# Attention scores by short matmuls, count blocks of 16 on both sides of the messages, and index lists fetched at landing, in a four-layer graph network

## Chip, core and metric

The kernel runs on one core of one Trainium2 chip. The metric is the device time of one execution in microseconds. A time "before" is the median of three runs.

## What is computed

Four graph layers run one after another over the same graph of N = 6250 nodes and E = 106250 edges (sorted by destination), 128 features each. Every layer ends in `x = _layernorm(x + layer(x))`. Only the first, a graph attention layer, is touched:

```python
xt = x @ W
r = rel_emb[edge_type] @ W_r
a1, a2, a3 = jnp.split(a, 3)
att = jax.nn.leaky_relu(xt[src] @ a1 + r @ a2 + xt[dst] @ a3, negative_slope=0.2)
att = att - att.max()
att_exp = jnp.exp(att)
att_sum = jax.ops.segment_sum(att_exp, dst, num_segments=n)
msg = (att_exp / (att_sum[dst] + 1e-10))[:, None] * xt[src]
out = jax.ops.segment_sum(msg, dst, num_segments=n)
```

So an edge's score is a sum of three numbers: one of its source node, one of its type (64 types), one of its destination node. The second layer (two GIN convolutions), the third (two RGCN convolutions) and the fourth (basis decomposition) follow.

## The kernel before

Edges lie in NCH = 832 chunks of P = 128 (one edge per partition). A half turn takes G = 16 chunks, a turn T two halves (k = 0, 1), and there are NB = 26 turns, so 52 halves, in each of the six passes (GAT, GIN1, GIN2, RGCN1, RGCN2, BASIS). Four chunks (a quad) share a window of W = 40 destination nodes, whose first node is in `base_i`.

The GAT pass, one half:

- SyncE (SP) copies 16 columns of source numbers into `idx[k]` (L574), once `chunk_done` says that the half that used `idx[k]` before is through.
- GpSimd (POOL) issues 16 indirect DMAs (L708), one per chunk: 128 rows of 129 floats of `table0` go to `msgs[k]`. A row holds x and, in column 128, the source's part of the score (`pcol`).
- VectorE (DVE) makes the one-hots of the destinations (L1694) and of the types (L1695), multiplies them with the destination parts `H` (L1703) and the type parts (L1706) and sums each row of 105 numbers up (L1711): `s_q`, the part of the score without the source.
- DVE adds the previous half's sums to `acc` (`add_group`, L1441 and L1446, after `chunk_done`), then, once the gathers have landed, the source's part (L1727, L1729) and takes the maximum, which TensorE (PE) spreads over the partitions in two small matmuls (L947, L949). ScalarE (ACT) takes the exponentials (L783, L784). Where the running maximum rose, it also rescales all of `acc` (L792). DVE multiplies the one-hots with them (L1747, L1748) and signals `weights_ready`.
- PE multiplies messages by weights (L963, 16 chunks, each as two passes over float32) and sums the weights (L975), then signals `chunk_done`.

Beside this the same loop builds, for the later GIN layer, a matrix of link counts ("links"): for each of 4 quads u of a turn, PE runs 4 chunks of 4 matmuls of 128x490 (`make_links`, L932) out of one-hots that DVE makes (`make_low` L1413 for the low bits of the source, `make_pos` L1421 for the rest, in a ring of two buffers, so that a chunk's buffer is free again two chunks later). ACT copies the four banks of a finished quad out and stores them (L771, L774), and PE may start the next quad once they are `cleared`.

The order within a half is written out by hand on each engine. On PE: links of quad 2k, chunks 0 and 1; the two small matmuls of the maximum; then messages of 4 chunks; links 2, 3; messages of 8 chunks; links 0, 1 of quad 2k+1; messages of 4 chunks; links 2, 3; the sums of the weights. In 12 of the halves (k = 0) there is also a `node` step of 512 nodes that are complete (L1141, L1144, L1160 on PE, L1787 to L1668 on DVE), and in the half after it a `node_end` step (L1822 to L1831 on DVE).

Before the first half there is a setup: windows' first nodes from `dst_q` (L1232 on), `pcol` by 49 matmuls (L905) and its DMA into column 128 of `table0` (L749), and `H`, the destinations' parts, by 13 matmuls of 512 columns (L910) with a copy by ACT each (L753). The program also has a branch for inputs whose windows are too wide (`needed > 0`), which this input doesn't take.

Of the kernel before, what the change touches and what calls it, by code (L numbers as in the profile page):

```python
# [26 lines left out]
P = 128  # L27
D = 128
# [52 lines left out]
def build(nc, N, E, x_rows, xT, src_pt, dst_pt, dst_q, et64_pt, et8_pt, et8_flat, mats, bias, avec, relT, tw0, tw1,  # L81
# [33 lines left out]
    with ctx:  # L115
# [11 lines left out]
        links = dram("links", [NB * SQ, P, COLS], BF16)  # L127
        h_parts = dram("h_parts", [P, TILES, 3 * D], BF16)
# [67 lines left out]
        ex = sb("ex", [P, 2, G])  # L196
# [11 lines left out]
        oh = work[:, 0:G * W].rearrange("p (g w) -> p g w", g=G)  # L208
# [3 lines left out]
        GAT_PARTS = G * W + G * LG  # L212
        assert GAT_PARTS + 4 * TURN <= WORK

# [67 lines left out]
        one_hot = [bank[4 + j][:, 0:8 * W].rearrange("p (g w) -> p g w", g=8) for j in range(2)]  # L282
        gat_hot = [oh[:, j * 8:(j + 1) * 8, :] for j in range(2)]
# [56 lines left out]
        parts_back = [sem(f"parts_back{i}") for i in range(PIECES)]  # L340
# [4 lines left out]
        acc_zeroed = sem("acc_zeroed")  # L345
        tw_loaded = sem("tw_loaded")
# [3 lines left out]
        spread_q = work[0:QP, 4 * QUAD * P:4 * QUAD * P + 3 * QP]  # L350
        block = ctx.enter_context(nc.Block())
# [156 lines left out]
        def step_at(p, e, name):  # L508
# [5 lines left out]
            ["iota", "pidx", "ident", "ones", "set1", "set2", "set3", "set4", "iota_p", "in_set_p", "zero_p", "pad", "qmin", "qcl", "qmsk", "qmax", "qspan", "qwide", "twice", "twice_in", "twice_max", "wide0", "wide1", "vv", "v3b", "u2b",  # L514
             "diag", "diagw"] + [f"need{j}" for j in range(NT)] +
            ["spans", "wide", "late", "later", "flag", "far", "keepf", "base_keep", "flag_i", "c64", "pcol", "base_i", "base_f", "rel", "neg1", "neg2", "neg3", "neg4",
# [3 lines left out]
        SETUP = {p: (9 if p == GAT else 5) for p in range(6)}  # L520
        CHAIN = {GAT: 2 * 13, RGCN1: 4, RGCN2: 4, BASIS: 4}
# [6 lines left out]
        def _(sp):  # L528
# [4 lines left out]
            sp.dma_start(relT_sb, relT).then_inc(head_loaded, 16)  # L533
            for k in range(4):
                cols = slice(XT[k] * P, XT[k + 1] * P)
                sp.dma_start(X[:, cols], xT[:, cols]).then_inc(x_loaded[k], 16)
# [6 lines left out]
            for p in range(6):  # L543
# [26 lines left out]
                def turn(T, t, _, middle=None, links=True):  # L570
                    for k in range(2):

                        sp.wait_ge(s["chunk_done", k], t)
                        sp.dma_start(idx[k][:], rows[:, bass.ds(T * (2 * G) + k * G, G)]).then_inc(idx_ready[k], 16)  # L574
                        if middle and k:
                            middle(0)
# [1315 lines left out]
```

## Time and profile before

| what | value |
|---|---|
| runs before | 6075.48 us median of 3 (6064.16 to 6079.3) |
| the profiled execution's own time | 6063.83 us |
| its span, first to last instruction | 6062.0 us |
| busy: PE, DVE, ACT, POOL | 3689.4, 2233.0, 525.1, 4040.2 us |
| mean granted clock of TensorE | 0.643 |

The profile is of one execution. "Busy" is the time in which an engine worked on at least one instruction. A row of a timeline gives the start and the length of an instruction (or of several alike that follow one another), its line, what it writes and reads, and in brackets the idle time before it and what ended it. The granted clock is 1.00 at 2.4 GHz and 0.50 at 1.2 GHz. Rows that follow are from this execution, whose own time is 11.7 us below the median of the runs.

### The profile page before, as it was taken

What the parts mean: (1) busy time and instruction counts of PE and PEld (TensorE: products, weight loads), DVE (VectorE), ACT (ScalarE), POOL (GpSimd) and SP (SyncE); (2) the same over time, 40 slices, a digit from 0 to 9 for tenths busy, and PEclk for the clock granted to TensorE, in tenths of its full rate; (3) what the DMA queues carried; (4) which work ended last, traced back from release to release, by engine and by line L of the source; (5) the groups of instructions that cost most, each with busy time, mean ns of one, the idle gap of its engine ahead of it and who ended that gap; (6) DMA issues with size and microseconds to landing.
All of it is one profiled execution on the core that took longest, in us unless ns stands there. A gap on an engine that the chain in (4) does not pass through costs nothing. (4 is left out here: it accounts for less than half of the span.)

```text
span 6062.0 us, 73765 instructions
## 1 busy us (share of the span) xinstructions
PE 3689.4 (61%) x21633; PEld 2809.1 (46%) x21634; DVE 2233.0 (37%) x6244; ACT 525.1 (9%) x909; POOL 4040.2 (67%) x4168
## 2 busy tenths in 40 slices
PE   5776776777799968897354555534444443444444
PEld 3343343343588867776333433333333333333333
DVE  5566666566534346665111111211111112221221
ACT  2222122222100000001000000000000000000000
POOL 4655655565477755554777777677777767777776
PEclk7666666676689989999555555655555555555555
DMA  4222222222366656665222222222222222222221
GB/s 103 74 76 76 75 78 71 70 81 77 100 165 167 170 147 169 171 173 156 53 81 76 71 80 80 91 52 56 56 57 56 56 51 52 57 56 56 56 57 51
DMA packets 441812, 530.82 MB, mean 88 GB/s; under 512 B 131664, under 2 KB 356435, under 8 KB 441675
## 3 DMA queue, kind: packets, MB, share of 16 engines
q0 software_dynamic: 133920, 276.53, 18.2%
q1 hardware_dynamic: 229323, 130.58, 8.3%
q10 hardware_dynamic: 78432, 122.26, 5.7%
q14 instruction: 97, 0.79, 0.0%
q8 instruction: 40, 0.66, 0.0%
HBM read 405.95 MB, written 124.17 MB: 87 GB/s over the span
## 5 line engine op out<-in xcount | busy, mean ns | idle before, releaser
L708 POOL DMA_INDIRECT msgs<-table_rel,idx x1664 | 1575.0, 947 | 572.8 <-issue 572.5
L963 PE MATMUL bank<-wo,msgs 128*128 128x40 f32 x4992 | 1076.9, 393 | 1150.2 <-DMA msgs<-table_rel,idx 803.6
L963 PEld LDWEIGHTS bank<-wo,msgs 128*128 128x128 f32 x4992 | 1041.9, 309 | 1260.3 <-DMA msgs<-table_rel,idx 709.5
L708 POOL DMA_INDIRECT msgs<-table,idx x832 | 880.7, 1059 | 678.7 <-DMA idx<-src_i 381.2
L708 POOL DMA_INDIRECT msgs<-table_gin,idx x832 | 791.2, 951 | 478.6 <-issue 291.6
L708 POOL DMA_INDIRECT msgs<-table_basis,idx x832 | 788.7, 948 | 271.5 <-issue 270.0
L932 PE MATMUL bank<-late,link_third 128*128 128x490 bf16 x1664 | 641.5, 558 | 253.6 <-DVE late L1421 175.6
L961 PE MATMUL bank<-wo,msgs 128*128 128x80 f32 x1664 | 403.7, 429 | 545.8 <-DMA msgs<-table_basis,idx 375.5
L1446 DVE TENSOR_TENSOR acc<-acc,bank 128x40 f32 x624 | 122.8, 197 | 1487.0 <-PE bank L963 1438.9
L961 PEld LDWEIGHTS bank<-wo,msgs 128*128 128x128 f32 x1664 | 367.8, 329 | 582.3 <-DMA msgs<-table_basis,idx 348.2
L1005 PE MATMUL bank<-msgs,xs 128*128 128x160 bf16 x5148 | 460.4, 257 | 65.4 <-DMA msgs<-links 33.8
L932 PEld LDWEIGHTS bank<-late,link_third 128*128 128x128 bf16 x1664 | 221.4, 143 | 558.8 <-issue 339.7
L1005 PEld LDWEIGHTS bank<-msgs,xs 128*128 128x128 bf16 x5148 | 431.7, 110 | 88.2 <-issue 48.1
L1421 DVE TENSOR_SCALAR late<-late 128x1960 bf16<-128x1960 f16 x416 | 307.6, 751 | 282.7 <-PE bank L932 282.2
L1444 DVE TENSOR_TENSOR acc<-acc,bank 128x80 f32 x208 | 49.6, 239 | 708.2 <-PE bank L961 685.9
L771 ACT ACTIVATE wo<-bank 128x490 bf16<-128x490 f32 x416 | 217.9, 576 | 724.1 <-PE bank L932 666.6
L987 PE MATMUL bank<-wo,msgs 128*128 128x40 f32 x1664 | 208.5, 284 | 22.6 <-DMA msgs<-table_gin,idx 22.3
L987 PEld LDWEIGHTS bank<-wo,msgs 128*128 128x128 f32 x1664 | 201.7, 195 | 36.4 <-DMA msgs<-table_gin,idx 24.9
L1005 PE MATMUL bank<-link_third,xs 128*128 128x160 bf16 x2496 | 190.9, 233 | 18.3 <-DMA link_third<-links 18.3
L1005 PEld LDWEIGHTS bank<-link_third,xs 128*128 128x128 bf16 x2496 | 176.8, 98 | 26.7 <-issue 26.7
L839 ACT ACTIVATE work<-bank,b_sb 128x512 f32<-128x512 f32 (+2 forms) x26 | 17.2, 662 | 1668.7 <-PE bank L1156 1017.5
L1751 DVE TENSOR_TENSOR bank<-bank,rel 128x320 f32<-128x320 f32 x312 | 140.3, 495 | 42.6 <-DVE acc L1444 8.3
(231 smaller groups left out, 3297.4 us busy)
## 6 DMA issues: line engine op xcount, KB each, us to landing
links<-wo ACTq DMA_DIRECT2D x208, 245.0 KB, 2.2
msgs<-links SPq DMA_DIRECT2D x156, 320.0 KB
link_third<-links SPq DMA_DIRECT2D x104, 320.0 KB
msgs<-table_rel,idx POOLq DMA_INDIRECT x1664
table_rel<-stage ACTq DMA_DIRECT2D x50, 512.0 KB, 3.0
table_rel<-late ACTq DMA_DIRECT2D x48, 512.0 KB, 3.2
msgs<-links SPq DMA_DIRECT2D x52, 360.0 KB
msgs<-table,idx POOLq DMA_INDIRECT x832
```

The costliest lines, as they stand in the source:

```text
L708: pool.indirect_dma_start(out=msgs[k][:, c, 0:width], out_offset=None, in_=tables[p], in_offset=bass.IndirectOffsetOnAxis(ap=idx[k][:, c:c ...
L771: nc.scalar.activation(link_out[h][:, FOURTHS[i] - first:FOURTHS[i + 1] - first], bank[BUILD[i]][:, 0:n], ACT.Copy).then_inc(cleared, 1)
L839: nc.scalar.activation(part(2, n), bank[2][:, 0:n], ACT.Identity, bias=bcol("bias1" if p == RGCN2 else "h_bias")).then_inc(a, 1)
L932: m = pe.matmul(bank[BUILD[n]][:, 0:FOURTHS[n + 1] - FOURTHS[n]], low_hot[u % 2][:, c, :], pos_ring[i % 2][:, FOURTHS[n]:FOURTHS[n + 1]], ...
L961: m = pe.matmul(o.rearrange("p (a w) -> p a w", a=2), msgs[k][:, c, 0:D], wo[k][:, :, c, :], **st)
L963: m = pe.matmul(o[:, 0:W], msgs[k][:, c, 0:D], wo[k][:, 0, c, :], **st)
L987: m = pe.matmul(bank[k][:, q * W:(q + 1) * W], msgs[k][:, c, 0:D], wo[k][:, 0, c, :], start=c % QUAD == 0, stop=c % QUAD == QUAD - 1)
L1005: m = pe.matmul(out_, xs[:, n, k, :], link_in[i % 3][:, :, (n - TP[i]) * W:(n - TP[i] + 1) * W], start=n + k == 0, stop=n == TILES - 1 and ...
L1421: vec.tensor_scalar(pos_ring[i % 2], count_row, pos[:, at:at + 1], None, ALU.is_equal).then_inc(pos_ready, 1)
L1444: m = vec.tensor_tensor(acc[:, :, win], acc[:, :, win], o.rearrange("p (a w) -> p a w", a=2), ALU.add)
L1446: m = vec.tensor_tensor(acc[:, 0, win], acc[:, 0, win], o[:, 0:W], ALU.add)
L1751: step(vec.tensor_tensor(one_hot[j], iota_8, over_8(rel[:, half_cols(T, k, j)]), ALU.is_equal))
```

## The change

1. **Scores by matmul.** The setup writes three lists to memory: for all edges in one row the type (`type_list`) and the destination's place in its window (`place_list`), and for each node its score part, split in three bfloat16 numbers that add up to it (`node_terms`). In the GAT pass SP brings, for each half, 2048 types to 64 partitions and 2048 places to 40 more, and the three numbers of the 40 nodes of each of the 4 windows. One DVE operation of 104x2048 (`make_side`) turns them into one-hots by partition, and PE multiplies each chunk's 104x128 one-hots by 104x3 numbers (`make_terms`, 16 matmuls with 3 columns). DVE sums the three columns and adds `neg`. L1695, L1697, L1703, L1706 and L1711 leave the pass.
2. **Order on PE and DVE.** All 16 link matmuls of quad 2k stand ahead of the messages, those of quad 2k+1 behind them, in the next half; the messages are one block. DVE makes the matching one-hots at other places, ACT's copies follow.
3. **Index lists at landing.** SP fetches `idx[k]` once the gathers that read it have landed, no longer at `chunk_done`.
4. **Setup.** The matmuls and copies for `H` move into the branch not taken. POOL waits for one more DMA of the head, SP's first `idx` waits for all three lists (`lists_out`).
5. `ex` goes from SBUF to PSUM, the destination one-hots `oh` from float32 to bfloat16.

The diff, cut to its core:

```diff
@@ setup: DVE, ACT, PE
+            tick0(vec.tensor_copy(type_half, stage[0][0:QP, :].bitcast(I32)), "type_list")
+            for k in range(2):
+                tick0(vec.tensor_scalar(place_half[:, k * QUAD * P:(k + 1) * QUAD * P], dq[:, k, :], bq[:, k:k + 1], None, ALU.subtract), f"place{k}")
...
+            tick0(vec.tensor_copy(node_split[:, :, 0], node_sums[:, :, 1]), "node_hi")
...
+            act.wait_ge(v0, V0["node_lo"])
+            act.dma_start(node_terms[0:NP, :].rearrange("(t p) c -> p t c", p=P), node_split).then_inc(lists_out, 16)
...
+                    m = pe.matmul(bank[3][:, 2 * n:2 * n + 2], X[:, n * P:(n + 1) * P], vv[:, 0:3:2], start=True, stop=True)
@@ SP, GAT pass
+                def side_turn(T, t, first, middle=None, links=True):
...
+                    for k in range(2):
+                        if first and k == 0:
+                            sp.wait_ge(emptied, off)
+                            sp.sem_inc(waited, 1)
+                            sp.wait_ge(lists_out, 16 * 3)
...
+                        if first:
+                            sp.wait_ge(s["chunk_done", k], t)
+                        else:
+                            before = sp.snap(T * (16 * QUAD))
+                            for q in range(GQ):
+                                sp.wait_ge(landed[k][q], before)
+                        sp.sem_inc(waited, 1)
+                        sp.dma_start(idx[k][:], rows[:, bass.ds(T * (2 * G) + k * G, G)]).then_inc(idx_ready[k], 16)
+                        if not first:
+                            sp.wait_ge(terms_made, sp.snap(T * 2 + (k - 1)))
+                            sp.sem_inc(waited, 1)
+                        edges = bass.ds(T * (2 * G * P) + k * G * P, G * P)
+                        sp.dma_start(side_in[k][0:64, :], type_list[0:1, edges].to_broadcast([64, G * P])).then_inc(side_loaded[k], 16)
+                        sp.dma_start(side_in[k][64:KINDS, :], place_list[0:1, edges].to_broadcast([W, G * P])).then_inc(side_loaded[k], 16)
+                        f = windows(sp, (T * 2 + k) * GQ, GQ)
+                        for q in range(GQ):
+                            sp.dma_start(terms[64:KINDS, k, q, :], node_terms[bass.ds(f[q], W), :]).then_inc(side_loaded[k], 16)
@@ ACT, GAT pass (store_links now takes one quad)
                     for k in range(2):
+                        if links and not (first and k == 0):
+                            store_links(2 * (1 - k) + 1, T if k else T - 1)
                         if middle:
                             middle(2 * k)
...
-                        if links:
-                            store_links(k, T)
+                        if links and p == GAT:
+                            store_links(2 * k, T)
@@ PE, GAT pass
+                def make_terms(k, T):
+
+                    pe.wait_ge(side_ready, pe.snap(T * 2 + (k + 1)))
+                    for c in range(G):
+                        m = pe.matmul(edge_terms[k][:, c, :], side_hot[k][:, c * P:(c + 1) * P], terms[:, k, c // QUAD, :], start=True, stop=True)
+                    m.then_inc(terms_made, 1)
...
                         if building:
-                            make_links(2 * k, (0, 1), T)
+                            if not (first and k == 0):
+                                make_links(2 * (1 - k) + 1, range(QUAD), T if k else T - 1)
+                            make_terms(k, T)
+                            if middle and k == 0:
+                                middle(0)
+                                middle(1)
...
+                        if building:
+                            make_links(2 * k, range(QUAD), T)
                         pe.wait_ge(s["weights_ready", k], t + 1)
...
-                            if building and q == 0:
-                                make_links(2 * k, (2, 3), T)
-                            if building and q == 2:
-                                make_links(2 * k + 1, (0, 1), T)
-                        if building:
-                            make_links(2 * k + 1, (2, 3), T)
@@ DVE, GAT pass
+                def make_side(k, T):
+
+                    dve.wait_ge(side_loaded[k], dve.snap(T * (16 * 6) + 16 * 6))
+                    vec.tensor_scalar(side_hot[k], side_in[k], kind[0:KINDS, 0:1], None, ALU.is_equal).then_inc(side_ready, 1)
...
+                        if later:
+                            make_pos(2 * kb + 1, (0, 1), Tb)
+                            add_group(kb, Tb, t if k else t - 1)
+                            make_pos(2 * kb + 1, (2, 3), Tb)
+                        split_sources(k, T)
+                        make_low(2 * k, T)
+                        dve.wait_ge(terms_made, dve.snap(T * 2 + (k + 1)))
+                        dve.sem_inc(waited, 1)
+                        step(vec.tensor_reduce(s_q[:], edge_terms[k], AX.X, ALU.add))
+                        settle()
+                        step(vec.tensor_tensor(s_q[:], s_q[:], neg[:, cols], ALU.add))
+                        make_pos(2 * k, (0, 1), T)
+                        settle()
+                        if middle:
+                            middle(2 * k)
...
+                        vec.tensor_reduce(gm[:, k:k + 1], att[:, k, :], AX.X, ALU.max).then_inc(gmax_part, 1)
+                        if k == 0:
+                            make_side(1, T)
+                        elif not (isinstance(T, int) and T == NB - 1):
+                            make_side(0, T + 1)
...
+                        make_low(2 * k + 1, T)
+                        dve.wait_ge(exp_ready, t * 4 + (2 * k + 2))
+                        vec.tensor_tensor(hot[:, 0:8, :], gat_hot[0], over_8(ex[:, k, 0:8]), ALU.mult)
+                        vec.tensor_tensor(hot[:, 8:16, :], gat_hot[1], over_8(ex[:, k, 8:16]), ALU.mult).then_inc(s["weights_ready", k], 1)
+                        make_pos(2 * k, (2, 3), T)
```

How the order of instructions moves. First PE, in the middle of a half k = 0 of the GAT pass, before: `bank<-wo,msgs` are messages, `bank<-late,link_third` links.

```order
L956 ISA [waits weights_ready0_0,gathering,taken0_0]
L963 MATMUL bank<-wo,msgs 128x40 [waits landed0_0]
L963 MATMUL bank<-wo,msgs 128x40 x3
L930 REGISTER_ALU
L932 MATMUL bank<-late,link_third 128x490 [waits pos_ready]
L932 MATMUL bank<-late,link_third 128x490 x3
L930 REGISTER_ALU
L932 MATMUL bank<-late,link_third 128x490 [waits pos_ready]
L932 MATMUL bank<-late,link_third 128x490 x3
L963 MATMUL bank<-wo,msgs 128x40 [waits landed0_1]
L963 MATMUL bank<-wo,msgs 128x40 x3
L963 MATMUL bank<-wo,msgs 128x40 [waits landed0_2]
```

PE at the same place in the changed kernel, from the last link matmuls of quad 0 on:

```order
L1006 MATMUL bank<-late,link_third 128x490 x3
L1039 REGISTER_ALU
L1045 ISA [waits weights_ready0_0,gathering,taken0_0]
L1052 MATMUL bank<-wo,msgs 128x40 [waits landed0_0]
L1052 MATMUL bank<-wo,msgs 128x40 x3
L1052 MATMUL bank<-wo,msgs 128x40 [waits landed0_1]
L1052 MATMUL bank<-wo,msgs 128x40 x3
L1052 MATMUL bank<-wo,msgs 128x40 [waits landed0_2]
L1052 MATMUL bank<-wo,msgs 128x40 x3
L1052 MATMUL bank<-wo,msgs 128x40 [waits landed0_3]
L1052 MATMUL bank<-wo,msgs 128x40 x3
L1058 MATMUL bank<-wo,ones 1x4x40 x4
```

The 16 chunks of messages stand together, with the sums of the weights right behind them. Second place, PE behind the links of quad 1, at the head of the next half (`terms,work` are the new short matmuls):

```order
L1004 REGISTER_ALU
L1006 MATMUL bank<-late,link_third 128x490 [waits pos_ready]
L1006 MATMUL bank<-late,link_third 128x490 x3
L1012 REGISTER_ALU
L1014 MATMUL bank<-terms,work 128x3 [waits side_ready]
L1014 MATMUL bank<-terms,work 128x3 x15
L1033 REGISTER_ALU
L1034 MATMUL bank<-ident,gm 1x128 [waits gmax_part]
L1036 MATMUL bank<-gx,ones 128x1 [waits gmax_row]
L1002 REGISTER_ALU
L1004 REGISTER_ALU [waits cleared,low_ready]
L1006 MATMUL bank<-late,link_third 128x490 [waits pos_ready]
```

The short matmuls and the two of the maximum now lie between two blocks of 16 link matmuls. Third place, SP, one turn of the GAT pass before:

```order
L574 ISA [waits chunk_done0_0]
L574 DMA idx<-src_i 128x16
L574 ISA [waits chunk_done1_0]
L574 DMA idx<-src_i 128x16
L396 REGISTER_ALU
L396 COMPARE_AND_BRANCH
```

and half a turn of it now:

```order
L624 ISA [waits landed0_3,landed0_2,landed0_0,landed0_1]
L624 DMA idx<-src_i 128x16
L626 ISA
L629 ISA [waits terms_made]
L629 DMA work<-type_list 64x2048
L630 DMA work<-place_list 40x2048
L384 ISA
L384 TENSOR_LOAD base_i
L633 ISA
L633 DMA terms<-node_terms 40x3
L633 ISA
L633 DMA terms<-node_terms 40x3
```

The wait is for landed gathers, not for PE, and seven DMAs (four of them of 40x3) stand where one did.

## Rows read from the trace of the kernel before

**Rows 1.** The page: busy time by engine, share of the span, instructions.
```profile
PE 3689.4 (61%) x21633; PEld 2809.1 (46%) x21634; DVE 2233.0 (37%) x6244; ACT 525.1 (9%) x909; POOL 4040.2 (67%) x4168
```
**Rows 2.** One line's instructions, L1748 on DVE (`weights_ready`), whole run.
```profile
L1748 DVE TENSOR_TENSOR wo<-work,ex x52: 471/472/473, 84.9 to 1579.6; 128x320 f32<-128x320 f32 x52
```
**Rows 3.** Timeline of one plain half: start us, us, engine, line, idle before.
```profile
701.57 0.47 DVE L1748 TENSOR_TENSOR wo<-work,ex 128x320 f32<-128x320 f32 x1
...
713.38 0.98 PE L963 MATMUL bank<-wo,msgs 128*128 128x40 f32 x8
...
714.18 1.84 PE L932 MATMUL bank<-late,link_third 128*128 128x490 bf16 x8
...
715.95 1.25 PE L975 MATMUL bank<-wo,ones 128*1 128x160 f32 x8
716.14 1.05 ACT L771 ACTIVATE wo<-bank 128x490 bf16<-128x490 f32 x2 [5.87 <-PE bank L932]
...
717.35 0.18 DVE L1441 TENSOR_TENSOR acc<-acc,bank 1x40 f32 x1 [1.24 <-PE bank L975]
...
719.18 0.17 DVE L1401 TENSOR_SCALAR late<-src_i 128x8 int32 x1
...
720.39 0.98 POOL L708 DMA_INDIRECT msgs<-table,idx  x1 [5.84 <-DMA idx<-src_i]
720.53 1.36 DVE L1421 TENSOR_SCALAR late<-late 128x1960 bf16<-128x1960 f16 x2
...
721.31 3.45 PE L932 MATMUL bank<-late,link_third 128*128 128x490 bf16 x8 [4.11 <-DVE late L1421]
...
721.81 0.17 DVE L1727 TENSOR_TENSOR att<-s_q,msgs 128x16 f32<-128x16 f32 x1
...
724.69 0.58 PE L947 MATMUL bank<-ident,gm 128*1 128x128 f32 x2
...
726.26 0.15 DVE L1739 TENSOR_TENSOR Rmax<-Rmax,bank 128x1 f32<-128x1 f32 x1
...
727.71 0.47 DVE L1748 TENSOR_TENSOR wo<-work,ex 128x320 f32<-128x320 f32 x1
```
**Rows 4.** Waits of POOL, 60 to 1600 us: total us, times, longest.
```profile
POOL msgs L708 <- DMA idx<-src_i: 381.2, 50, 19.2
POOL msgs L708 <- issue: 244.6, 781, 1.7
```
**Rows 5.** The page's groups of gathers: busy us, mean ns; idle before.
```profile
L708 POOL DMA_INDIRECT msgs<-table,idx x832 | 880.7, 1059 | 678.7 <-DMA idx<-src_i 381.2
L708 POOL DMA_INDIRECT msgs<-table_gin,idx x832 | 791.2, 951 | 478.6 <-issue 291.6
```
**Rows 6.** Stretches: us, busy PE, PEld, DVE, ACT, POOL, granted clock, DMA share, GB/s.
```profile
721.00:725.00 4.00, 3.69 (x10) 1.12 (x10) 2.06 (x6) 0.00 (x0) 3.08 (x4) 0.50 0.22 50
733.00:735.00 2.00, 2.00 (x17) 1.92 (x16) 1.38 (x5) 1.05 (x2) 1.48 (x2) 0.91 0.15 33
```
**Rows 7.** Groups by line to 1450 us: the longest score operation, the rescales.
```profile
L1711 DVE TENSOR_REDUCE s_q<-work 128x16 f32<-128x1680 f32 x48 | 90.9, 1893 | 0.0
...
L792 ACT ACTIVATE acc<-acc,alpha 128x12560 f32<-128x12560 f32 x5 | 53.8, 10763 | 2.1 <-ACT ex L784 2.1
```
**Rows 8.** Groups of PE, whole run: short bf16 matmuls of a later pass.
```profile
L1015 PE MATMUL bank<-wo 128*40 128x40 bf16 x832 | 25.6, 180 | 0.0
```
**Rows 9.** Timeline: a half with a node step, then one with `node_end`.
```profile
637.49 0.47 DVE L1748 TENSOR_TENSOR wo<-work,ex 128x320 f32<-128x320 f32 x1
...
673.19 0.47 DVE L1748 TENSOR_TENSOR wo<-work,ex 128x320 f32<-128x320 f32 x1
...
694.01 1.22 DVE L1822 COPY acc<-bank 128x1024 f32 x1
```
**Rows 10.** Timeline of the start, 45 to 59 us.
```profile
45.30 0.40 ACTq L749 DMA_DIRECT2D table<-pcol  x1
...
58.74 0.99 POOL L708 DMA_INDIRECT msgs<-table,idx  x1 [52.97 <-issue]
```

More of the change, by code:

```diff
@@ L345, in build @@
         acc_zeroed = sem("acc_zeroed")
+        lists_out = sem("lists_out")
+        side_loaded = [sem(f"side_loaded{k}") for k in range(2)]
+        side_ready, terms_made = (sem(n) for n in ("side_ready", "terms_made"))
         tw_loaded = sem("tw_loaded")
@@ L574, in turn @@
                         sp.dma_start(idx[k][:], rows[:, bass.ds(T * (2 * G) + k * G, G)]).then_inc(idx_ready[k], 16)
+                        if middle and k:
+                            middle(0)
+                def side_turn(T, t, first, middle=None, links=True):
+                    if not links:
+                        turn(T, t, first, middle)
+                        return
+                    for k in range(2):
[3 more added lines that the diff above has]
+                            sp.wait_ge(lists_out, 16 * 3)
+                            sp.wait_ge(v0, V0["base_i"])
+                            sp.wait_ge(s["setup"], sp.snap(needed * ((NSW + 1) * SETUP[p])))
+                            sp.sem_inc(waited, 1)
[9 more added lines that the diff above has]
+                            sp.wait_ge(terms_made, sp.snap(T * 2 + (k - 1)))
+                            sp.sem_inc(waited, 1)
+                        edges = bass.ds(T * (2 * G * P) + k * G * P, G * P)
[4 more added lines that the diff above has]
+                            sp.dma_start(terms[64:KINDS, k, q, :], node_terms[bass.ds(f[q], W), :]).then_inc(side_loaded[k], 16)
                         if middle and k:
@@ L775, in store_links, with turn @@
                                           link_out[h]).then_inc(links_out[h], 16)
-                def turn(T, t, _, middle=None, links=True):
+                def turn(T, t, first, middle=None, links=True):
                     for k in range(2):
+                        if links and not (first and k == 0):
+                            store_links(2 * (1 - k) + 1, T if k else T - 1)
                         if middle:
@@ L883, in _ @@
                     act.wait_ge(acc_zeroed, 1)
-                    edge_pass(act, p, needed, off, turn, (node, nothing, node_end))
+                    edge_pass(act, p, needed, off, turn, (node, nothing, node_end), flush=flush)
                 else:
@@ L1301, in _ @@
             needed, off = sweeping(dve)
[L1302 removed]
+            with dve.If(needed > 0):
+                dve.wait_ge(a0, len(QS))
+                dve.sem_inc(waited, 1)
             dve.wait_ge(edges_loaded, 48)
@@ L1697, in turn @@
                             step(vec.tensor_copy(logit[:, :, W + 64], neg[:, cols]))
-                            if links and later:
-                                make_pos(2 * kb + 1, (0, 1), Tb)
                             settle()
@@ L1707, in turn @@
                                                    c64_p.unsqueeze(1).broadcast_to([P, G, 64]), ALU.mult))
-                            if links and later:
-                                make_pos(2 * kb + 1, (2, 3), Tb)
                             settle()
@@ L1716, in turn @@
                                 add_group(kb, Tb, t if k else t - 1)
-                            if links:
-                                split_sources(k, T)
-                                make_low(2 * k, T)
-                                make_pos(2 * k, (0, 1), T)
-                            if middle:
-                                middle(2 * k)
                             dve.wait_ge(gathering, t * 2 + (k + 1))
```

163 lines of the change are left out of this document (123 added, 40 removed).

## Prediction

> **What bounds the kernel now.** I read the page first. No engine is busy all the time: POOL leads with 67% of the span, PE has 61% [rows 1]. So a stage has to be read by its waits. The change touches only the setup and the first pass, whose 52 halves put `weights_ready` out between 84.9 and 1579.6 us [rows 2], 29.3 us apart on average. All later passes run the same code, and I give them no change.
>
> The timeline of one plain half [rows 3] shows a closed chain between PE and DVE. The weights are ready at 702.0. PE does messages and links until 717.2 (715.95 + 1.25), DVE adds the sums from 717.35 to 719.2, makes one-hots, PE starts links at 721.3, and the maximum's small matmul at 724.7 stands behind those links although its input was ready at 722.4. From there it takes 3.5 us to the next weights at 728.2. The half took 26.1 us. The score operations (L1695 to L1711) lie beside PE's work and are on no path: DVE's last wait is for PE.
>
> POOL is not the bound: in this pass it waits 381 us for `idx`, 50 times, 7.6 us each [rows 4], since `idx` is fetched at `chunk_done` and arrives 3 us later chunk done at 717.2, gather at 720.4 [rows 3]. But it is near. A gather takes 1.059 us [rows 5], and the gap behind it is 0.313 us (244.6 / 781) [rows 4]: 16 of them are 22.0 us a half. **A chain quicker than 22 us a half gains nothing more**, save in halves with a node step, where the chain stays longer than that.
>
> The clock: 2.4 GHz is granted only in pieces. In 721 to 725, with links on PE, it is 0.50; in 733 to 735, after an unbroken stretch of links, 0.91 [rows 6]. Eight link matmuls take 3.45 us at 1.2 GHz and 1.84 at 2.4, eight passes of messages 0.98 at 2.4 [rows 3].
>
> **The new half, step by step,** from `chunk_done` = 0:
> - DVE: the sums as now, to 1.9 (717.35 to 719.2); two `make_pos`, 1.4, to 3.3; sources and `make_low`, 719.18 to 720.53, so 1.35, to 4.7 [rows 3].
> - PE meanwhile: links 0 and 1 at once at 2.4 GHz, 1.84; links 2 and 3 behind DVE's two one-hots, to 4.5. Then 16 short matmuls. The pass lacks them. From below, the nearest rows are 832 short bf16 matmuls in 25.6 us, 0.03 each [rows 8], so 0.5; from above, a link matmul at 1.2 GHz, 0.43 each, 6.9. I take 0.1 each, 1.6, since 3 columns are closer to 40 than to 490: to 6.1.
> - DVE: sum of the three columns and `neg`. From below two operations like L1727, 0.35; from above L1711's 1.9 [rows 7], which is 35 times larger. With the waits I take 0.45. Two `make_pos`, 1.4, then three operations to the maximum, 0.6: 8.5.
> - Maximum to `gmax_all`, 724.69 to 726.26, 1.6; 10.1. `make_side` (104x2048, the size of one `make_pos`, 0.7) takes the place of one that stands there now. Weights are ready 1.9 later, but PE is already at its 16 links: 6.9 at 1.2 GHz, 3.7 at 2.4. Their start is at 1.2 GHz, as PE was mostly idle before them. In 721 to 725 eight links did not lift the clock, a longer stretch up to 733 did [rows 6], so I take ten at 0.43 and six at 0.23: 5.7, to 15.8.
> - Messages, 32 passes at 0.12, 3.9 (at 1.2 GHz about twice that), and the sums of weights, 1.25: **20.9 us**, against 26.1.
>
> So the chain drops below POOL's 22.0, and POOL sets the plain half. `make_side` is one more fast 16-bit operation on DVE. A gather costs 1.059 us here and 0.951 in the GIN pass [rows 5]: 1.7 us a half beside eight `make_pos` (6 us), so one more costs some 0.2. I set 22.2. The Trainium skill (SBUF — State Buffer, "SBUF: two separate sides") says that a VectorE operation in a two-port mode locks GpSimd's descriptor writing out for its whole length. By that rule the price were the full 0.7 of such an operation, 22.7 a half and some 15 us more in all; the trace shows only about 0.3 of each such microsecond lost.
>
> The terms (halves: 29 plain, 12 with a node step, 11 behind one):
> - plain: 26.2 − 22.2 = 4.0, 29 times: −116.
> - With `node_end`: 28.4 before (673.19 to 701.57) [rows 3, 9]. Its extra 2.3 stays: 23.2 now. −5.2, 11 times: −57.
> - With a node step: 35.7 before (637.49 to 673.19) [rows 9], 9.6 more than plain. Now PE's node step waits for ACT's copies of quad 3: 2.7 us (two pairs like L771 at 716.14) [rows 3] behind links that end at 4.5, so 7.2, not far from the 6.1 at which the short matmuls end. The 9.6 stays: 30.5. −5.2, 12 times: −62.
> - Rescales, 5 of 10.8 us on ACT [rows 7]: the copies of quad 2k now queue behind them, and the links of the next quad wait for those at once, +4 each: +20.
> - Setup: `node_terms` is a second DMA of 6272 tiny pieces on ACT's queue. The first, `pcol`, is issued at 45.3 and POOL starts at 58.7 [rows 10], 13.4 later. SP now fetches the first `idx` after both, and that takes 3 us more: +16. Below: both at once, +3; above: each at twice the time, +30. The 13 matmuls for `H` and their copies are worth nothing, as POOL's start covered them.
> - Tail: links of quad 3 and their copies now lie behind the last half: +6.
> - Loop ends: DVE, PE and SP pay some 3 us at a branch, 14 times; before, PE's lay under DVE's sums. At most 45, at least 0; POOL's slack covers most: +15.
> - Seven DMAs instead of one on SP, 416 KB a half in all, have a whole half to land; the lists of half k are asked for when the gathers before it land and used 22 us later. Cover: that half. `ex` in PSUM, `oh` in bf16, PE's `vv` pair: 0 within 0.1 a half.
>
> Sum: −116 − 57 − 62 + 20 + 16 + 6 + 15 = −178. Against the profiled execution's own 6063.8 that is 5886; the median of the runs is 11.7 above it, 6075.5, and gives 5897. I forecast **5897 us**.
>
> **Rivals.**
> - A, *POOL's floor is lower*: with gathers at 1.25 us apart as DVE works less (0.951 + 0.3 [rows 4, 5]), the floor is 20.0 and the chain of 20.9 counts: plain 5.3, so 29 times 1.3 more: 5859. For it: five long score operations go. Against it: eight `make_pos` and a ninth like them stay.
> - B, *the clock falls within the messages*: messages and sums at 1.2 GHz are 4 us longer, a half of 24.9. Plain 1.3, others 1.2: −38 −28, and +57 of fixed costs: −9, 6067. For it: the messages' passes have 40 columns each and stood between links until now. Against it: they follow 16 link matmuls.
> - C, *PE stays at 1.2 GHz*, slower than before: both blocks and the messages at half rate are 1.3 + 5.2 + 2.4 more (16 links 6.9, messages and sums twice, links behind them 6.9 for 4.5), 29.8 a half, as the links that filled the gap ahead of the maximum now stand between it and the messages. Plain +3.6, others +3.7: 104 + 85 + 57 = 246: 6321. It decides from 25.1 us a half on, where the halves' gain (1.1 × 52) no longer pays the fixed 57. For it: a mean granted clock of 0.643 over the run, and blocks of eight links that don't lift it (721 to 725 in [rows 6]). Against it: blocks are twice as long, and PE has no gap from the maximum to `chunk_done`.
> - D, *the lists come late*: if DVE waits 3.5 us a half for `side_loaded`, the gain of the halves is gone: about 6075. Against it: DMA share 0.22 in [rows 6].
>
> **How the numbers follow.** A measurement of this kernel can tell 0.3%, 18 us, from no change. The forecast has 0.62, A 0.12, B 0.12, C 0.08, D 0.06. Low end: A with the short start, 5859 − 13 and 10 for loop ends: 5835. High end: halfway from the forecast to B, 5982, with the long start (+14) and loop ends at their full price (+30): 6025; left out are most of B and D, and C. Faster: the forecast, A, and a third of B and D each, which lie around it with wide errors: 0.80. Same: their middle third, 0.06. Slower: C and their last third, 0.14.
>
> **What would show it.** In the changed profile: gathers of the first pass back to back, with no wait for `idx`; plain halves 22 us apart; eight-link groups at 1.84 behind the messages and the first group ahead of them at 3.4; the granted clock near 1.00 in the messages; the first gather at about 75 us. I am wrong if POOL still waits several us a half, if `side_loaded` ends DVE's waits, or if the messages run at 0.50.

## Result and profile after

| | kernel before | changed kernel |
|---|---|---|
| time, median | 6072.93 us (4 runs, 6064.16 to 6079.3) | 5779.04 us (4 runs, 5774.06 to 5804.79) |
| ratio, 95% interval | | 0.9525 (0.9499 to 0.9551) |
| profiled execution, own time | 6063.83 us | 5804.79 us, span 5803.0 |
| mean granted clock | 0.643 | 0.679 |

The change takes 294 us off the time; the forecast was 178. The page's first line, and the groups of gathers:

```profile
PE 3464.8 (60%) x22441; PEld 2693.2 (46%) x22442; DVE 2013.1 (35%) x6000; ACT 516.2 (9%) x896; POOL 4049.0 (70%) x4168
...
L767 POOL DMA_INDIRECT msgs<-table,idx x832 | 863.7, 1038 | 416.0 <-issue 340.5
```

PE is busy 225 us less than in [rows 1], though it has 808 instructions more. A gather of the first pass takes 1.038 us, not 1.059 [rows 5], with one fast 16-bit operation more on DVE (`make_side`) and five long ones fewer. The line that puts `weights_ready` out, beside [rows 2]:

```profile
L1925 DVE TENSOR_TENSOR wo<-work,bank x52: 468/468/471, 106.3 to 1299.9; 128x320 f32<-128x320 bf16 x52
```

The first is 21.4 us later, the last 279.7 us earlier: the 51 intervals shrank from 1494.6 to 1193.6 us, by 301. The first gather of the GIN pass moved from 1612.0 to 1325.0. The later passes run the same code and take 4449.9 and 4478.0 us in these two profiled executions, 4456.8 in a further one of the changed kernel. So the profiled execution of the changed kernel, which is 26 us over the median of its runs, is long in passes that the change doesn't touch. By kind of half, from the starts of these 52 operations (a rescale starts some 0.1 us ahead of the weights that open a half, and is counted to that half; two of the five fall into halves behind a node step):

| halves | count | mean before | mean after | forecast |
|---|---|---|---|---|
| plain | 24 | 26.54 | 19.88 | 26.2 to 22.2 |
| with a node step | 12 | 34.33 | 29.82 | 35.7 to 30.5 |
| behind one (`node_end`) | 12 | 29.17 | 23.75 | 28.4 to 23.2 |
| others, with a rescale | 3 | 31.94 | 24.53 | 4 more on top of its kind |

A plain half of the changed kernel, in the timeline (start, length, engine, line, idle before), beside [rows 3]:

```profile
602.33 1.25 PE L1058 MATMUL bank<-wo,ones 128*1 128x160 f32 x8
603.51 1.84 PE L1006 MATMUL bank<-late,link_third 128*128 128x490 bf16 x8
603.72 0.18 DVE L1546 TENSOR_TENSOR acc<-acc,bank 1x40 f32 x1 [1.38 <-PE bank L1058]
...
605.55 1.50 DVE L1526 TENSOR_SCALAR late<-late 128x1960 bf16<-128x1960 f16 x2
606.36 1.84 PE L1006 MATMUL bank<-late,link_third 128*128 128x490 bf16 x8 [1.01 <-DVE late L1526]
...
608.04 0.54 PE L1014 MATMUL bank<-terms,work 104*128 104x3 bf16 x16
...
608.90 0.23 DVE L1894 TENSOR_REDUCE s_q<-bank 128x16 f32<-128x48 f32 x1
...
611.42 0.59 PE L1034 MATMUL bank<-ident,gm 128*1 128x128 f32 x2 [2.84 <-DVE gm L1909]
612.44 0.58 PE L1036 MATMUL bank<-gx,ones 1*128 1x1 f32 x2 [0.43 <-DVE gx L1915]
612.96 5.97 PE L1006 MATMUL bank<-late,link_third 128*128 128x490 bf16 x16
...
618.76 3.66 PE L1052 MATMUL bank<-wo,msgs 128*128 128x40 f32 x32
622.35 1.25 PE L1058 MATMUL bank<-wo,ones 128*1 128x160 f32 x8
```

(L1058 are the sums of the weights, L1006 links, L1014 the short matmuls, L1034 and L1036 the maximum's, L1052 messages.) From the end of one L1058 (603.58) to the next (623.60) is 20.0 us. PE has one long stop in it, the 2.84 us ahead of the maximum's matmul L1034. The 16 links behind that stop take 5.97 us and all that follows runs at full rate: the messages in 3.66, and links behind messages, as at 603.51, in 1.84 a group. The granted clock by stretches (the last three numbers are the clock, the DMA share, GB/s):

```profile
606.00:608.50 2.50, 2.14 (x24) 1.25 (x24) 1.73 (x8) 0.17 (x1) 1.89 (x3) 1.00 0.23 55
608.50:611.40 2.90, 0.09 (x4) 0.00 (x0) 2.69 (x11) 1.93 (x4) 2.29 (x3) 0.96 0.70 130
611.40:613.00 1.60, 1.14 (x5) 0.63 (x6) 0.99 (x2) 0.00 (x0) 1.29 (x2) 0.50 0.84 293
613.00:616.00 3.00, 3.00 (x9) 1.14 (x9) 2.57 (x11) 0.37 (x2) 2.19 (x3) 0.50 0.56 160
616.00:618.70 2.70, 2.70 (x9) 1.09 (x8) 2.15 (x4) 0.00 (x0) 2.15 (x2) 0.63 0.21 49
...
618.70:623.60 4.90, 4.90 (x43) 4.25 (x42) 0.99 (x2) 2.10 (x4) 3.83 (x4) 1.00 0.50 150
```

The clock is at its higher level ahead of the stop, at the lower one (0.50) for the maximum and the first links behind it, and back at 1.00 in the messages and sums.

The waits of POOL and of PE, 60 to 1300 and 60 to 1400 us, beside [rows 4]:

```profile
POOL msgs L767 <- issue: 340.5, 829, 9.4
POOL msgs L767 <- DMA idx<-src_i: 75.6, 3, 75.0
```
```profile
PE bank L1034 <- DVE gm L1909: 234.4, 51, 18.2
PE bank L1006 <- DVE late L1526: 45.6, 47, 1.0
```

Of POOL's 75.6 us for `idx`, 75.0 are the start. It still stands idle for up to 9.4 us at a time (counted as issue, that is with nothing that the profile shows as awaited), mostly around a node step or a rescale. And DVE waits for gathers 16.7 us in the whole pass, 14.4 of them in the first half. So POOL is not the bound that my forecast made it; the chain between PE and DVE still is.

### The profile page after: what moved, and what is told of

The parts are those of the page before. It is cut to its first block and busy times, and to the rows that moved or that the text cites. A ratio compares the mean times of both kernels' runs of the same rounds, so it can differ in the third digit from the quotient of the medians.

```text
span 5803.0 us, 76095 instructions
## 1 busy us (share of the span) xinstructions
PE 3464.8 (60%) x22441; PEld 2693.2 (46%) x22442; DVE 2013.1 (35%) x6000; ACT 516.2 (9%) x896; POOL 4049.0 (70%) x4168
## 5 line engine op out<-in xcount | busy, mean ns | idle before, releaser
L1052 PE MATMUL bank<-wo,msgs 128*128 128x40 f32 x4992 | 963.8, 368 | 1040.4 <-DMA msgs<-table_rel,idx 812.2
L1052 PEld LDWEIGHTS bank<-wo,msgs 128*128 128x128 f32 x4992 | 919.8, 280 | 1123.3 <-DMA msgs<-table_rel,idx 722.5
L767 POOL DMA_INDIRECT msgs<-table,idx x832 | 863.7, 1038 | 416.0 <-issue 340.5
L1050 PEld LDWEIGHTS bank<-wo,msgs 128*128 128x128 f32 x1664 | 367.8, 328 | 591.2 <-DMA msgs<-table_basis,idx 354.9
L1006 PE MATMUL bank<-late,link_third 128*128 128x490 bf16 x1664 | 500.9, 463 | 69.3 <-DVE late L1526 45.6
L1006 PEld LDWEIGHTS bank<-late,link_third 128*128 128x128 bf16 x1664 | 181.8, 118 | 354.5 <-issue 177.6
L1070 PE MATMUL bank<-wo,msgs 128*128 128x40 f32 x1664 | 209.0, 283 | 25.5 <-DMA msgs<-table_gin,idx 25.3
L1070 PEld LDWEIGHTS bank<-wo,msgs 128*128 128x128 f32 x1664 | 201.4, 194 | 40.2 <-DMA msgs<-table_gin,idx 28.1
L1034 PE MATMUL bank<-ident,gm 128*1 128x128 f32 x104 | 27.2, 357 | 237.2 <-DVE gm L1909 234.4
```

What stands on the lines that cost most here:

```text
L767: pool.indirect_dma_start(out=msgs[k][:, c, 0:width], out_offset=None, in_=tables[p], in_offset=bass.IndirectOffsetOnAxis(ap=idx[k][:, c:c ...
L1006: m = pe.matmul(bank[BUILD[n]][:, 0:FOURTHS[n + 1] - FOURTHS[n]], low_hot[u % 2][:, c, :], pos_ring[i % 2][:, FOURTHS[n]:FOURTHS[n + 1]], ...
L1034: pe.matmul(bank[7][0:1, 0:P], gm[:, k:k + 1], ident[:], start=True, stop=True).then_inc(gmax_t, 1)
L1050: m = pe.matmul(o.rearrange("p (a w) -> p a w", a=2), msgs[k][:, c, 0:D], wo[k][:, :, c, :], **st)
L1052: m = pe.matmul(o[:, 0:W], msgs[k][:, c, 0:D], wo[k][:, 0, c, :], **st)
L1070: m = pe.matmul(bank[k][:, q * W:(q + 1) * W], msgs[k][:, c, 0:D], wo[k][:, 0, c, :], start=c % QUAD == 0, stop=c % QUAD == QUAD - 1)
```

## Experiments

Each kernel is compared with the kernel before in the same series on the same chip. The changed kernel has 0.9525 in the result above, whose figures stand in its rows below, and 0.9526 in a later series (`after_again`).

**Which part made the gain.** Four kernels undo or do one part.

`old_order`: order of PE, DVE and ACT as before, scores by matmul and early fetch kept.

```diff
-    make_links(2 * (1 - k) + 1, range(QUAD), T if k else T - 1)
     make_terms(k, T)
+    make_links(2 * k, (0, 1), T)
...
-    make_links(2 * k, range(QUAD), T)
...
+        if building and q == 0:
+            make_links(2 * k, (2, 3), T)
+        if building and q == 2:
+            make_links(2 * k + 1, (0, 1), T)
+    make_links(2 * k + 1, (2, 3), T)
```

> The changed kernel with the old order of the first pass: links of a half in pieces ahead of the maximum and between the messages, DVE's and ACT's order as before; the scores still come from short matmuls, and the lists and the early index fetch stay. Theory (the block order made the gain, by a shorter PE-DVE chain): plain halves back at about 26, the time at 6060 to 6110 us, since the start is 21 us later than before and nothing else is won. Rival S (the 5.8 us of score operations off DVE made the gain): plain halves near 20 to 21, time about 5800. Rival P (index lists at landing made it): halves near 21.5, time about 5870.

`scores_on_dve`: the score operations back on DVE, everything else of the change kept.

```diff
-dve.wait_ge(terms_made, dve.snap(T * 2 + (k + 1)))
-step(vec.tensor_reduce(s_q[:], edge_terms[k], AX.X, ALU.add))
+step(vec.tensor_tensor(logit[:, :, W:W + 64], iota_p.unsqueeze(1).broadcast_to([P, G, 64]),
+                       et64_i[:, cols].unsqueeze(2).broadcast_to([P, G, 64]), ALU.is_equal))
...
+step(vec.tensor_reduce(s_q[:], logit[:, :, 0:W + 65], AX.X, ALU.add))
```

> The changed kernel with the scores back on DVE (no lists, no short matmuls, no make_side, H computed again), new order and early index fetch kept. Theory: DVE has 3.5 us of slack a half ahead of the sums (it waits 160 us for PE there, 46 times); the score operations take 1.22 + 0.17 + 1.26 + 1.21 + 1.89 = 5.75 us, so they push the sums back by 2.3 us and save some 1.0 us behind them: +1.2 us a half, plain 21.3, and the start is 20 us earlier: time 5780 to 5870, most likely 5825. Rival S (DVE's work makes the time): +5.75 us in each of 52 halves, less 20: about 6060.

`idx_late`: the changed kernel with `idx` fetched at `chunk_done`.

```diff
-for q in range(GQ):
-    sp.wait_ge(landed[k][q], before)
+sp.wait_ge(s["chunk_done", k], t)
 sp.dma_start(idx[k][:], rows[:, bass.ds(T * (2 * G) + k * G, G)]).then_inc(idx_ready[k], 16)
```

> The changed kernel with the first pass's index lists fetched at chunk_done again; all else kept. Theory: the two buffers and the long node halves leave GpSimd 1.5 us a half of slack, and a fetch that is late by 3 us counts once after each idle stretch: +0 to +20 us, time 5780 to 5800. Rival P (GpSimd is what sets the pass): 3 us in each of about 50 halves, +150 us, time 5930.

`idx_alone`: the reverse of that edit, in the kernel before, and nothing else.

> The kernel before with nothing but the early index fetch (idx asked for when the gathers before it have landed). Theory: the PE-DVE chain of 26 us sets the half, GpSimd's wait of 7.6 us for idx turns into an equal wait for chunk_done: 6060 to 6080, no change. Rival P: each half 3 us shorter, about 5920.

| kernel | median us | ratio, 95% | plain half | pass clock |
|---|---|---|---|---|
| before | 6068.8 | 1 | 26.54 | 0.65 |
| `idx_alone` | 6093.02 | 1.0045 (1.0028 to 1.0062) | 26.83 | |
| `old_order` | 6109.75 | 1.0073 (1.0056 to 1.0090) | 26.79 | 0.65 |
| `scores_on_dve` | 5896.81 | 0.9712 (0.9696 to 0.9729) | 22.92 | 0.75 |
| changed kernel | 5779.04 | 0.9525 (0.9499 to 0.9551) | 19.88 | 0.79 |
| `idx_late` | 5790.6 | 0.9532 (0.9512 to 0.9552) | 19.98 | |

The order is what made the gain. Without it the other parts, `ex` in PSUM and the bfloat16 one-hots among them, make the kernel 0.7% slower (`old_order`); with the order and without the scores by matmul, beside the fetch that is worth nothing, 2.9% are won (`scores_on_dve`). The early fetch is worth nothing in either kernel: in `idx_alone` POOL's wait for `idx`, 381.2 us in 50 times [rows 4], is gone (0.3 us), and idle time counted as issue stands in its place, 631.9 us where 244.6 were. Taking the scores off DVE is thus worth nothing in the old order, and 1.9% in the new one (0.9712 to 0.9525).

Why the scores count in the new order, a timeline of `scores_on_dve` behind a `chunk_done` (end of L1040) shows:

```profile
593.32 1.25 PE L1040 MATMUL bank<-wo,ones 128*1 128x160 f32 x8
...
594.21 1.90 DVE L1877 TENSOR_REDUCE s_q<-work 128x16 f32<-128x1680 f32 x1
...
596.87 0.18 DVE L1523 TENSOR_TENSOR acc<-acc,bank 1x40 f32 x1 [0.76 <-DVE s_q L1877]
...
599.46 3.13 PE L989 MATMUL bank<-late,link_third 128*128 128x490 bf16 x8 [3.12 <-DVE late L1503]
```

PE is done at 594.6, and DVE starts its sums only at 596.87, 2.3 us late, as the 5.75 us of score operations less 3.5 of slack say. But then PE stands for 3.12 us between two groups of links, the second group runs mostly at half rate (3.13 for 1.84, where 3.45 is half rate), and the delay grows. PE waits 161 us for DVE's one-hots in all, against 46 in the changed kernel. I had priced the delay alone, +1.2 us a half, and expected 5825; it measured 5897. Two terms were missing: these new stops themselves, 115 us more, and the clock behind them, with 41 us more for PE's links and messages (531.4 and 188.4 us, against 492.3 and 186.9 in the rows below).

The same work in the two orders, groups of PE in the first pass: first `old_order`, 100 to 1625 us, then the changed kernel, 106 to 1300.

```profile
L1004 PE MATMUL bank<-late,link_third 128*128 128x490 bf16 x1632 | 628.3, 557 | 223.0 <-DVE late L1523 138.8 <-ACT wo L837 54.7 <-DVE work L1959 18.6
L1043 PE MATMUL bank<-wo,msgs 128*128 128x40 f32 x1632 | 291.5, 348 | 115.2 <-DVE wo L1924 115.2
```
```profile
L1006 PE MATMUL bank<-late,link_third 128*128 128x490 bf16 x1635 | 492.3, 463 | 69.3 <-DVE late L1526 45.6 <-ACT wo L837 19.3 <-issue 4.3
L1052 PE MATMUL bank<-wo,msgs 128*128 128x40 f32 x1632 | 186.9, 280 | 0.0
```

Links and messages are 136 and 105 us shorter at equal work, and the idle time ahead of them falls from 338 to 69 us, of which about 190 come back ahead of the maximum (48.6 us in `old_order`, 234.4 in the changed kernel). 241 of the 329 us between the two passes are thus PE's own time on equal work, with the mean granted clock up from 0.65 to 0.79; the rest is mainly waiting.

**Is POOL the floor?** `ballast` puts an operation of its own on POOL ahead of each half's gathers; `extra_gather` and `extra_two` put one and two more gathers there. None of it is read by anything. The iota line is `ballast`'s, the gathers (n is 1 or 2) the others'; their semaphores are left out here.

```diff
 pool.sem_inc(gathering, 1)
+pool.iota(H[:, 4400:5900].bitcast(I32), pattern=[[1, 1500]], base=0, channel_multiplier=0)
+for e in range(n):
+    pool.indirect_dma_start(
+        out=H[:, 4400 + e * (D + 1):4400 + (e + 1) * (D + 1)], out_offset=None, in_=tables[p],
+        in_offset=bass.IndirectOffsetOnAxis(ap=idx[k][:, e:e + 1], axis=0))
 for c in range(n_q * QUAD):
```

> The changed kernel with one operation more on GpSimd ahead of each half's gathers in the first pass (an iota of 1500 columns into a region that is read by nothing, about 1.4 us). Theory (GpSimd has 1.5 us of slack a half through the node halves): four halves need 4 x 22.9 = 91.6 us on GpSimd against 92.2 in the chain, so 0 to 20 us more. Rival F (GpSimd sets the plain halves, as predicted): 1.4 us in each of 29 plain halves, +41; in all of them +73.

> The changed kernel with one gather more ahead of each half's sixteen in the first pass, into a region that is read by nothing. It costs GpSimd what any gather does, 1.04 + 0.31 = 1.35 us, and nothing on the port that an iota takes from DVE. Theory (GpSimd is under the chain by 6.2 us in every four halves, 86 against 92.2): 4 x 22.9 = 91.4 us still lies under 92.2, so 0 to 15 us more than the changed kernel, and hardly a wait of DVE for a gather. Rival F (GpSimd sets the plain halves, as predicted, or all): +39 or +70 us.

> The same with two gathers more a half. Theory: 4 x 24.2 = 96.8 us on GpSimd now lies over the chain's 92.2, so GpSimd sets the pass: 4.6 us in each of 13 groups of four halves, +60 us (40 to 80), and DVE waits for gathers in most groups. Rival F: twice the price of one, +78 or +140 us, with the first gather costing as much as the second.

> The changed kernel itself, unchanged, as the measure for the three others on this chip: 0.950 to 0.955 of the kernel before, 5770 to 5800 us.

| kernel | median us | ratio, 95% | against the changed kernel | DVE's waits for gathers, behind the start |
|---|---|---|---|---|
| `after_again` | 5778.94 | 0.9526 (0.9511 to 0.9542) | | none |
| `extra_gather` | 5791.67 | 0.9543 (0.9527 to 0.9559) | +13 us | 7 us, 3 times |
| `extra_two` | 5827.37 | 0.9600 (0.9584 to 0.9616) | +48 us | 43 us, 15 times |
| `ballast` | 5831.51 | 0.9585 (0.9563 to 0.9607) | +36 us by the ratios | 3.4 us, once |

The first extra gather (70 us of work on POOL in all) costs 13 us by the medians (the intervals overlap), the second 36 more. That is a slack that runs out, as the expectations had it: POOL's work in four halves, 91.4 us, under the chain's 92.2 with one extra gather, and 96.8, over it, with two. In `extra_gather` DVE's waits for gathers explain only 7 us of the difference; what the rest is, no row shows. The row of `extra_two`, among DVE's waits from 110 to 1350 us:

```profile
DVE att L1914 <- DMA msgs<-table,idx: 43.2, 15, 4.5
```

`ballast` missed its expectation, and for another reason than the rival's: DVE hardly waits for gathers there. Its timeline around one of the added operations (the window ends at 543, so the last row has four of its eight links):

```profile
539.51 3.10 DVE L1532 TENSOR_SCALAR late<-late 128x1960 bf16<-128x1960 f16 x2
540.03 1.42 POOL L769 IOTA H<- 128x1500 int32 x1
...
542.03 1.28 PE L1012 MATMUL bank<-late,link_third 128*128 128x490 bf16 x4 [2.72 <-DVE late L1532]
```

Two one-hots that take 1.36 to 1.50 us elsewhere take 3.10 with the iota among them. 17 of the 416 such operations (0.73 us each as a rule) are longer than 1.5 us in `ballast`, every one with an iota beside it, and none is longer than 1.1 in `after_again`. PE then stands for 2.72 us, the eight links behind take 2.92 us for 1.84, and the half has 23.2. The Trainium skill (SBUF — State Buffer, "SBUF: two separate sides") calls the port pair of VectorE and GpSimd an exclusive lock which blocks the other side for the whole instruction. By that rule, this trace agrees for the iota's length: 1.6 us more against its 1.42, though the one-hot that gave way had started 0.5 us ahead of it. For gathers it does not: in the changed kernel's trace, from 110 us on, the 399 gathers of the first pass that meet none of these large one-hots take 0.960 us on the mean, and the 410 that do take 1.116, so they lose some 0.16 us, where one such operation lasts 0.7.

**What the clock is worth.** `warm` fills PE's stop with matmuls that nothing reads, into the message bank of the half, which the messages overwrite: 14 as shown and 3 more behind the maximum's first matmul. `first_idx_early` lets SP fetch the first two `idx` ahead of its wait for the lists. `warm_early` is both, `warm_more` adds to both 24 matmuls in the halves behind a node step. Semaphores are left out here.

```diff
 make_terms(k, T)
...
+for _ in range(14):
+    pe.matmul(bank[k][:, 0:3 * P], ident_b[:], ident_b[:].unsqueeze(1).broadcast_to([P, 3, P]), start=True, stop=True)
 pe.wait_ge(gmax_part, t * 2 + (k + 1))
```
```diff
+for h in range(2):
+    sp.dma_start(idx[h][:], rows[:, bass.ds(T * (2 * G) + h * G, G)]).then_inc(idx_ready[h], 16)
 sp.wait_ge(lists_out, 16 * 3)
...
```

> The changed kernel with 14 bf16 matmuls of 384 columns (identity by identity, into the message bank of the half, which the messages overwrite) behind the short matmuls, and 3 more behind the maximum's first matmul, so that PE hardly idles ahead of the maximum. Theory: the granted clock stays at full, the 16 links of block B take 3.7 us instead of 5.97, and the chain of a half loses 2.3 us; then GpSimd's 21.5 us a half (16 gathers of 1.04 with 0.30 between) is the floor: four halves 86 instead of 92.2, the pass 60 to 80 us shorter, time 5700 to 5720, and GpSimd's waits but for the first gone. Rival W (the clock is not to be had this way, or the added matmuls push the maximum back): no gain or up to 50 us slower.

> The changed kernel with SyncE's first two index fetches ahead of its wait for the three lists (lists_out); all else kept. Theory: the first gathers start when table0's last column has landed instead of 3 us behind the node_terms store: some 15 us earlier, the first scores then at about 88 instead of 102.6; time 10 to 16 us less, 5763 to 5770. Rival L: the column's store itself is slowed by the second store of tiny pieces beside it, or the lists become the last thing waited for: under 5 us.

> Both edits at once. If they act in different stretches, as I think, the gains add: 75 to 95 us less than the changed kernel, 5685 to 5705. If the clock rival W holds: what first_idx_early gives alone.

> Warm PE and early first lists as before, and 24 more matmuls of 384 columns ahead of the maximum in the half behind a node step (38 in all there), where PE still idled 4.1 us and the clock was at half in the 16 links that followed. Theory: those halves go from 23.6 to about 21.3, 12 times: 20 to 30 us less than warm_early, 5720 to 5730. Rival W: the clock falls there for another reason, no gain.

| kernel | median us | ratio, 95% | plain | node | behind | pass clock |
|---|---|---|---|---|---|---|
| changed kernel | 5779.04 | 0.9525 (0.9499 to 0.9551) | 19.88 | 29.82 | 23.75 | 0.79 |
| `warm` | 5764.61 | 0.9474 (0.9453 to 0.9495) | 18.87 | 28.20 | 24.10 | 0.88 |
| `first_idx_early` | 5777.29 | 0.9499 (0.9476 to 0.9522) | 19.85 | 29.71 | 24.03 | |
| `warm_early` | 5747.94 | 0.9447 (0.9427 to 0.9468) | 18.91 | 28.76 | 24.04 | |
| `warm_more` | 5722.5 | 0.9431 (0.9415 to 0.9447) | 18.79 | 28.34 | 23.25 | 0.91 |

The kernel before had 6080.76 us beside the middle three and 6067.77 beside `warm_more`, so they are compared by their ratios. `first_idx_early` gives 16 us by the ratios (0.0026), as expected, though their intervals overlap; its first gather starts at 64.6 us, not at 80.7 as in the changed kernel or 77.7 as in `warm` beside it. `warm` gives 31 us (0.0051), half of what I expected, and `warm_early` 47, their sum, where I expected 75 to 95. A plain half of `warm`:

```profile
587.30 0.54 PE L1021 MATMUL bank<-terms,work 104*128 104x3 bf16 x16
587.70 2.44 PE L999 MATMUL bank<-ident_b 128*128 128x384 bf16 x14
590.67 0.38 PE L1042 MATMUL bank<-ident,gm 128*1 128x128 f32 x2 [0.53 <-DVE gm L1919]
590.98 0.66 PE L999 MATMUL bank<-ident_b 128*128 128x384 bf16 x3
591.69 0.38 PE L1046 MATMUL bank<-gx,ones 1*128 1x1 f32 x2
592.00 1.84 PE L1013 MATMUL bank<-late,link_third 128*128 128x490 bf16 x8
594.72 1.84 PE L1013 MATMUL bank<-late,link_third 128*128 128x490 bf16 x8 [0.88 <-DVE late L1536]
596.40 3.66 PE L1062 MATMUL bank<-wo,msgs 128*128 128x40 f32 x32
```

Here the mechanism is as I thought: the maximum is not held back, the 16 links take 4.56 us with a wait of 0.88 for DVE among them, for 5.97, and the half has 18.2 us. But only a part of the halves reaches that: the plain ones have 18.87 on the mean, those with a node step are 1.6 us shorter, and those behind one are no shorter at all. In 21 of the 52 halves of `warm`, 9 of the 12 behind a node step among them, the clock also falls in a place where it had not: the sums of the weights take 1.96 to 2.29 us for 1.25, which happens once in 52 in the changed kernel (the last section shows one). With the third edit the halves behind a node step get 0.8 us shorter (I expected 2.3) and the kernel 0.16% quicker by the ratios, whose intervals overlap. `warm_more` has the lowest time of all, 0.9431 of the kernel before and 0.990 of the changed one (0.9431 / 0.9526).

## Why the prediction was wrong

The direction, the chain and the clock held; the size did not. The step that failed is "So the chain drops below POOL's 22.0, and POOL sets the plain half", with the 22.2 that I set.

- **POOL's floor.** The price of POOL's work was near: 16 gathers at 1.038 us and gaps of 0.31 are 21.5 a half. What failed was to hold that against the plain half alone. A half with a node step takes 30 us, and POOL, two buffers ahead, works through it. Four halves have 30.0 + 22.7 + 19.6 + 19.9 = 92.2 us in the chain and 86 on POOL. `extra_gather` and `extra_two` show this slack and its end. This alone is (22.2 − 19.9) × 29 = 67 us of the missing 116.
- **The chain** of 20.9 is 20.0 in the rows. The term that was mis-sized is the short matmuls: 0.54 us for 16, where I took 1.6, and 0.5 was my lower bound. The rest came out close: links of the first block end 4.6 us behind `chunk_done` (4.5 said), `gmax_all` comes at 9.4 (10.1), the second block takes 5.97 (5.7), messages and sums 4.8 (5.15). The split of the second block into ten links at the lower clock and six at the higher leaned on a misreading, "after an unbroken stretch of links": behind 728.4 PE ran eight passes of messages and eight links, and the clock was 0.50 in all of 729 to 733.
- **Base of the plain half.** 26.2 came from one half, whose rows say 26.1, and the mean is 26.54: some 8 us over 24 halves.
- **Half with a node step, half behind one:** −4.5 and −5.4 us a half, where I said −5.2 for both; 119 us in all, as forecast.
- **Rescales and loop ends,** +35 in my sum, are not to be seen. A rescale costs no more than before: with one, a half behind a node step has 29.2 against 22.7 without, where it had 35.8 against 27.8, and the three other halves are 7.4 us shorter. DVE's idle time at branches (25.7 us, 10 times) lies ahead of the wait for PE.
- **Setup:** +16 said, +21.4 measured to the first weights and +22.0 to the first gather. Other executions of this setup have their first weights at 102.9 to 103.7 us, +18 or +19. 13 to 16 of it are SP's wait for the lists: `first_idx_early` has its first gather at 64.6 us. What the rest is wasn't tried by itself; the added load of `et64_q` and the wider `pcol` matmuls lie there.
- **Tail:** +6 said, −7.3 measured from the last weights to the first GIN gather, since the last half's sums no longer stand behind links.
- **Rivals.** A, the chain as the bound in plain halves, is what happened, though not for its reason: the floor is 21.5, not 20.0. B and C did not come: messages at 1.00, 3.66 us. D neither: DVE waits for a list once, at the start.
- **`idx` at landing** was to open POOL's floor for the shorter half, and I read the 381 us of waiting as a reserve that the change would draw on. `idx_late` shows 0.07% for it, within the intervals.

Sum against sum, up to the first GIN gather: forecast −178, measured −287; halves −200 against −301, start +16 against +21, tail +6 against −7. Of the 101 us that the halves gained beyond the forecast, 66 lie in those without a node step or `node_end` (182 us gained for 116), and 35 are the rescales and loop ends.

What stays open: why `idx_alone` is slower by 0.45% (20 us more in its 51 intervals, with a granted clock of 0.635 in the pass for 0.649), and `old_order` by 0.73%. In its profiled execution, 38 us longer than that of the kernel before, the first weights are 17 us later, and 26 us lie in the halves with and behind a node step, 1.1 more each; 7 come back behind the pass.

## What to carry to other kernels

A floor of one engine has to be held against the mean of the stretch over which its buffers let it run ahead, not against the shortest step: here 21.5 us a half did not bind halves of 19.9, as every fourth has 30. Where the clock follows PE's idle stretches, an order that gathers PE's work into one block and leaves one stop is worth more than the waits that it removes (here most of the 329 us were PE's own time on equal work), and each new wait costs the clock behind it as well. Work taken off an engine that has slack is worth nothing until another part of the change uses up that slack.

## What the runs showed of the hardware

- 16 matmuls of 104x128 by 104x3 take 0.54 us, 0.034 each; their price was the least certain of the forecast.
- An operation on POOL of 1.42 us lengthened two one-hots of DVE by 1.6 us (`ballast`), while a gather took 1.116 us beside large one-hots on DVE and 0.960 without one (changed kernel).
- The granted clock is not told by what PE did just before it alone. In `warm` it fell while PE was busy without a gap or nearly so, in the sums of weights and the links behind them, and came back in the next stretch:

```profile
551.00:555.00 4.00, 3.12 (x18) 1.61 (x16) 4.00 (x11) 0.29 (x2) 3.15 (x3) 1.00 0.30 73
555.00:559.00 4.00, 4.00 (x34) 3.56 (x34) 0.54 (x1) 1.95 (x4) 2.62 (x3) 0.93 0.48 148
559.00:563.00 4.00, 3.81 (x13) 1.26 (x11) 2.05 (x10) 0.00 (x0) 1.67 (x2) 0.65 0.24 60
563.00:567.00 4.00, 3.97 (x36) 2.37 (x37) 3.30 (x13) 1.46 (x3) 3.09 (x4) 1.00 0.22 59
```

By single microseconds, PE was busy without a gap from 555 to 562, and the clock 1.00 up to 558, 0.70 in the next one and 0.50 from 559 to 561. The sums, 1.25 us elsewhere, took 2.09 there, and eight links 2.63 for 1.84. This happens in 21 of 52 halves of `warm`, 19 of `warm_more` and one of the changed kernel. What lowered it is open; it is one reason why `warm` gained half of what was expected.
